# The last chunk's permutations: high and low parts as 256 columns of one pass

## The edit

The two parts of a group lie side by side in one tile (`z_parts`, `o_parts`), 128 columns each, and one pass of 256 columns takes both through a block of the permutation matrix. A group's product then fills two banks instead of one, so the banks are dealt anew. The sum of the two halves is made on DVE: behind pick by a reduction over two elements in place of the copy, behind place by a second addition. `down_last` starts on the first two of four GELU results, and `pick_last(0)` is in two halves around the turning of the second group's z.

```diff
-        banks_z = [ps_b, ps_a[0]]
-        banks_x = [ps_up[2], ps_up[3]]
-        banks_p = [ps_a[1], ps_b]
-        banks_up = [ps_up, [*ps_a, ps_b, ps_dn]]
+        banks_z = [ps_b, ps_dn]
+        banks_x = ps_up[2:4]
+        banks_p = [ps_a, [ps_b, ps_a[0]]]
+        banks_up = [ps_up, [ps_a[1], ps_dn, ps_b, ps_a[0]]]
         banks_d = ps_up[0:2]
-        banks_o = ps_up[2:4]
+        banks_o = [ps_up[2:4], ps_a]
+        z_parts, o_parts = [y_h, y_l], [h_h, h_l]
...
+        def parts(bank):
+            return bank[:, :].rearrange("p (t k n) -> p k t n", t=2, k=2)
...
             def picked_last(g):
-                ve.wait_ge(s_lp, g + 1)
-                ve.tensor_copy(gat[:, :, P * g:P * g + P],
-                               banks_p[g][:, :].rearrange("p (t n) -> p t n", t=HT)).then_inc(s_lg, 1)
+                for f in range(NF):
+                    ve.wait_ge(s_lp, NF * g + f + 1)
+                    ve.tensor_reduce(gat[:, TPF * f:TPF * f + TPF, P * g:P * g + P],
+                                     banks_p[g][f][:, :].rearrange("p (t k n) -> p t n k", t=TPF, k=2),
+                                     AX.X, ALU.add).then_inc(s_lg, 1)
...
             def full_last(g):
-                ve.wait_ge(s_lq, g + 1)
-                ve.wait_ge(s_xe, NG * (NCH - 1) + g + 1)
-                ve.tensor_tensor(z[:, :, P * g:P * g + P], banks_o[g][:, :].rearrange("p (r n) -> p r n", r=PH),
-                                 x1T[:, :, P * g:P * g + P], ALU.add).then_inc(s_lf, 1)
+                for f in range(2):
+                    rows = slice(2 * f, 2 * f + 2)
+                    cols = slice(P * g, P * g + P)
+                    ve.wait_ge(s_lq, 2 * g + f + 1)
+                    ve.wait_ge(s_xe, NG * (NCH - 1) + g + 1)
+                    both = parts(banks_o[g][f])
+                    ve.tensor_tensor(z[:, rows, cols], both[:, 0], x1T[:, rows, cols], ALU.add).then_inc(s_lv, 1)
+                    ve.wait_ge(s_lv, 2 * g + f + 1)
+                    ve.tensor_tensor(z[:, rows, cols], both[:, 1], z[:, rows, cols], ALU.add).then_inc(s_lf, 1)
...
-            def pick_last(g):
+            def pick_last(g, f):
...
-                    pe.wait_ge(s_ll, 1)
-                cols = slice(P * g, P * g + P)
-                for part, ready, piece in ((y_h, s_lh, 0), (y_l, s_ll, 1)):
-                    pe.wait_ge(ready, g + 1)
-                    for t in range(HT):
-                        for r in range(PH):
-                            last = mm(banks_p[g][:, P * t:P * t + P], pick[:, r, P * t:P * t + P], part[:, r, cols],
-                                      start=(piece, t, r) == (0, 0, 0), stop=(piece, t, r) == (1, HT - 1, PH - 1))
+                    pe.wait_ge(s_lg, NF)
+                pe.wait_ge(s_ll, g + 1)
+                for t in range(TPF * f, TPF * f + TPF):
+                    for r in range(PH):
+                        last = mm(banks_p[g][f][:, TN * (t % TPF):TN * (t % TPF) + TN], pick[:, r, P * t:P * t + P],
+                                  z_parts[g][:, r, :], start=r == 0, stop=r == PH - 1)
                 last.then_inc(s_lp, 1)
...
             def down_last(g):
+                for pair in range(2):
+                    pe.wait_ge(s_la, HPT * g + 2 * pair + 2)
+                    for t in range(HT):
+                        for q in range(2 * pair, 2 * pair + 2):
...
             def place_last(g):
-                pe.wait_ge(s_la, HPT)
-                for part, ready, piece in ((h_h, s_oh, 0), (h_l, s_ol, 1)):
-                    pe.wait_ge(ready, g + 1)
-                    for r in range(PH):
-                        for t in range(HT):
...
-                last.then_inc(s_lq, 1)
+                pe.wait_ge(s_la, HPT * (g + 1))
+                pe.wait_ge(s_ol, g + 1)
+                for r in range(PH):
+                    for t in range(HT):
+                        last = mm(banks_o[g][r // 2][:, TN * (r % 2):TN * (r % 2) + TN], place[:, t, P * r:P * r + P],
+                                  o_parts[g][:, t, :], start=t == 0, stop=t == HT - 1)
+                    if r % 2:
+                        last.then_inc(s_lq, 1)
...
             conv_last(1)
-            pick_last(0)
+            pick_last(0, 0)
             turn_z_last(1)
+            pick_last(0, 1)
             turn_x1_last(1)
             up_last(0)
-            pick_last(1)
+            for f in range(NF):
+                pick_last(1, f)
             down_last(0)
             up_last(1)
             place_last(0)
```

More of the change, by code:

```diff
@@ L194, in adaln_ffn @@
         s_oh, s_ol = sem("last_oT_high"), sem("last_oT_low")
-        s_lq, s_lf = sem("last_placed"), sem("last_full")
+        s_lq, s_lv, s_lf = sem("last_placed"), sem("last_high_added"), sem("last_full")
         s_out = [sem(f"last_out{g}") for g in range(NG)]
@@ L309, in _ @@
             for g in range(NG):
-                sp.wait_ge(s_lf, g + 1)
+                sp.wait_ge(s_lf, 2 * g + 2)
                 cols = slice(P * g, P * g + P)
@@ L451, in high_last @@
                 sc.wait_ge(s_lz, g + 1)
-                sc.copy(tokens(y_h, g), turned(banks_z[g])).then_inc(s_lh, 1)
+                sc.copy(tokens(z_parts[g], 0), turned(banks_z[g])).then_inc(s_lh, 1)
             def gelu_last(g):
@@ L461, in out_high @@
                 sc.wait_ge(s_ld, g + 1)
-                sc.copy(h_h[:, :, P * g:P * g + P], banks_d[g][:, :].rearrange("p (t n) -> p t n", t=HT)).then_inc(s_oh, 1)
+                sc.copy(o_parts[g][:, :, 0:P], banks_d[g][:, :].rearrange("p (t n) -> p t n", t=HT)).then_inc(s_oh, 1)
             def keep_x(i, g):
@@ L641, in low_last @@
                 ve.wait_ge(s_lh, g + 1)
-                ve.tensor_tensor(tokens(y_l, g), turned(banks_z[g]), tokens(y_h.bitcast(F32), g),
+                ve.tensor_tensor(tokens(z_parts[g], 1), turned(banks_z[g]), tokens(z_parts[g].bitcast(F32), 0),
                                  ALU.subtract).then_inc(s_ll, 1)
             def picked_last(g):
-                ve.wait_ge(s_lp, g + 1)
-                ve.tensor_copy(gat[:, :, P * g:P * g + P],
-                               banks_p[g][:, :].rearrange("p (t n) -> p t n", t=HT)).then_inc(s_lg, 1)
+                for f in range(NF):
[3 more added lines that the diff above has]
+                                     AX.X, ALU.add).then_inc(s_lg, 1)
             def out_low(g):
                 ve.wait_ge(s_oh, g + 1)
-                ve.tensor_tensor(h_l[:, :, P * g:P * g + P], banks_d[g][:, :].rearrange("p (t n) -> p t n", t=HT),
-                                 h_h[:, :, P * g:P * g + P].bitcast(F32), ALU.subtract).then_inc(s_ol, 1)
+                ve.tensor_tensor(o_parts[g][:, :, P:TN], banks_d[g][:, :].rearrange("p (t n) -> p t n", t=HT),
+                                 o_parts[g][:, :, 0:P].bitcast(F32), ALU.subtract).then_inc(s_ol, 1)
             def full_last(g):
-                ve.wait_ge(s_lq, g + 1)
-                ve.wait_ge(s_xe, NG * (NCH - 1) + g + 1)
-                ve.tensor_tensor(z[:, :, P * g:P * g + P], banks_o[g][:, :].rearrange("p (r n) -> p r n", r=PH),
-                                 x1T[:, :, P * g:P * g + P], ALU.add).then_inc(s_lf, 1)
+                for f in range(2):
[7 more added lines that the diff above has]
+                    ve.tensor_tensor(z[:, rows, cols], both[:, 1], z[:, rows, cols], ALU.add).then_inc(s_lf, 1)
             def count_up():
@@ L934, in turn_z_last @@
                     pe.wait_ge(s_x1, NG * NCH)
+                else:
+                    pe.wait_ge(s_oe, NF * (NCH - 1))
                 for q in range(4):
@@ L949, in pick_last @@
                 else:
-                    pe.wait_ge(s_ll, 1)
-                cols = slice(P * g, P * g + P)
-                for part, ready, piece in ((y_h, s_lh, 0), (y_l, s_ll, 1)):
-                    pe.wait_ge(ready, g + 1)
-                    for t in range(HT):
-                        for r in range(PH):
-                            last = mm(banks_p[g][:, P * t:P * t + P], pick[:, r, P * t:P * t + P], part[:, r, cols],
-                                      start=(piece, t, r) == (0, 0, 0), stop=(piece, t, r) == (1, HT - 1, PH - 1))
+                    pe.wait_ge(s_lg, NF)
[4 more added lines that the diff above has]
+                                  z_parts[g][:, r, :], start=r == 0, stop=r == PH - 1)
                 last.then_inc(s_lp, 1)
             def up_last(g):
-                pe.wait_ge(s_lg, g + 1)
+                pe.wait_ge(s_lg, NF * (g + 1))
                 if g == 0:
@@ L965, in up_last @@
                     pe.wait_ge(s_lb, 2 * NG)
-                else:
-                    pe.wait_ge(s_ll, NG)
-                    pe.wait_ge(s_oe, NF * (NCH - 1))
                 for t in range(HT):
@@ L976, in down_last @@
             def down_last(g):
-                pe.wait_ge(s_la, HPT * (g + 1))
-                for t in range(HT):
[L980 to L983, removed]
+                for pair in range(2):
```

(14 more changed lines are left out.)

## The program it belongs to

```python
x = x + L0_ffn(L0_cond(x, ...), ...)          # mixing per batch, 512x512 product, LoRA experts
x = x + L1_ffn(L1_cond(x, ...), up, down, perm)

def L1_ffn(x, up, down, perm):                # after a grouped convolution with 9 taps
    t = x.reshape(b * l, 512)[:, perm]        # 16 heads of 32
    t = gelu(einsum('bhd,hdm->bhm', t.reshape(b * l, 16, 32), up))      # up: 16 x 32 x 128
    t = einsum('bhm,hmd->bhd', t, down).reshape(b * l, 512)
    return t[:, argsort(perm)]
```

## The kernel as it stood

| | |
|---|---|
| Time, median of 3 runs | 282.09 us (281.83 to 282.32) |
| Profiled execution: its own time | 282.45 us |
| Profiled execution: span | 280.6 us |
| PE busy | 264.5 us (94%) |
| PEld, DVE, ACT, POOL busy | 201.4, 104.3, 113.4, 76.3 us |
| Last TensorE work (place, second group) | 272.92 to 276.69 us |
| Last addition on DVE | 276.72 to 277.41 us |

### Profiler output for the unedited kernel

One profiled execution on the slowest core, in us unless ns is written; L12 is line 12 of the kernel. 1 busy time (PEld: TensorE's weight loads), 2 busy tenths in 40 slices (PEclk: granted clock), 3 DMA queues, 4 the chain that ended last, 5 costly groups with the idle time before them and its releaser, 6 DMA issues.

```text
span 280.6 us, 5531 instructions
## 1 busy us (share of the span) xinstructions
PE 264.5 (94%) x2095; PEld 201.4 (72%) x2095; DVE 104.3 (37%) x212; ACT 113.4 (40%) x197; POOL 76.3 (27%) x69
## 2 busy tenths in 40 slices
PE   2877999899999999999999999999999999999884
PEld 1347898768685878587768776877688767658884
DVE  0553576363526253316330733063316331023120
ACT  5600321222472257234733383337432753152440
POOL 4000000003212271327041704071407240648000
PEclk9995799999999999999999999999999999999997
DMA  6538800405343464345533635264516432645101
GB/s 210 217 137 206 242 0 7 118 29 181 83 116 37 168 120 112 51 151 131 111 57 134 143 65 107 105 159 74 110 76 186 65 45 80 184 76 63 19 23 54
DMA packets 30640, 29.83 MB, mean 106 GB/s; under 512 B 5146, under 2 KB 26010, under 8 KB 30242
## 3 DMA queue, kind: packets, MB, share of 16 engines
q1 hardware_dynamic: 25250, 22.29, 25.3%
q0 software_dynamic: 5376, 7.34, 16.6%
HBM read 13.63 MB, written 11.80 MB: 91 GB/s over the span
## 4 chain that ended last, share of the span: by engine, by line
PE 84%; DMA 6%; issue 5%; DVE 2%; ACT 2%; SPq 1%; POOL 0%; POOLq 0%; ACTq 0%
PE ps_b L859 10%; PE ps_b L861 9%; PE ps_b L860 9%; PE ps_a L859 7%; PE ps_up L833 6%; PE ps_a L802 6%; PE ps_a L860 6%; PE ps_a L861 6%; PE ps_up L881 5%; PE ps_dn L899 4%; DMA kern_tab<-kern 3%; PE ps_up L993 3%; PE ps_up L854 2%; PE ps_up L842 2%; PE ps_a L956 1%
## 5 line engine op out<-in xcount | busy, mean ns | idle before, releaser
L339 POOL DMA_INDIRECT gat<-ztab,index x28 | 27.5, 981 | 124.7 <-issue 62.8
L348 POOL DMA_INDIRECT out_t<-oT,isc x28 | 44.4, 1586 | 41.9 <-ACT oT L447 35.5
L859 PE MATMUL ps_a<-y_h,dw_h 128*128 128x256 f32 x128 | 37.8, 295 | 0.8 <-DVE hf L593 0.8
L860 PE MATMUL ps_a<-y_l,dw_h 128*128 128x256 f32 x128 | 36.1, 282 | 0.0
L861 PE MATMUL ps_a<-y_h,dw_l 128*128 128x256 f32 x128 | 36.0, 282 | 0.0
L441 ACT ACTIVATE act<-ps_up 128x512 f32<-128x512 f32 x56 | 29.0, 604 | 10.3 <-PE ps_up L881 10.1
L411 ACT CAST y_h<-yf 128x512 fp32r<-128x512 f32 x16 | 9.8, 619 | 55.2 <-DVE yf L544 36.2
L607 DVE TENSOR_TENSOR x<-ps_b,xr 128x512 f32<-128x512 f32 x14 | 9.7, 691 | 52.9 <-PE ps_b L861 52.9
L859 PEld LDWEIGHTS ps_a<-y_h,dw_h 128*128 128x128 f32 x128 | 24.3, 190 | 3.3 <-issue 2.0
L593 DVE TENSOR_TENSOR hf<-ps_a,coefT 128x512 f32<-128x512 f32 x16 | 11.1, 691 | 37.9 <-PE ps_a L861 37.7
L859 PE MATMUL ps_b<-Wt_h,y_h 128*128 128x512 f32 x56 | 24.7, 442 | 0.4 <-issue 0.4
(11 more groups left out here) (178 smaller groups left out, 418.5 us busy)
## 6 DMA issues: line engine op xcount, KB each, us to landing
xs<-in_x SPq DMA_DIRECT2D x16, 256.0 KB, 2.9
x1p<-x SPq DMA_DIRECT2D x64, 64.0 KB, 2.1
ztab<-z SPq DMA_DIRECT2D x7, 512.0 KB, 2.7
out_t<-x1T SPq DMA_DIRECT2D x14, 256.0 KB, 2.7
stage_w<-in_down SPq DMA_DIRECT2D x1, 1024.0 KB, 5.8
stage_w<-in_Wt SPq DMA_DIRECT2D x1, 1024.0 KB, 7.7
stage_w<-in_up SPq DMA_DIRECT2D x1, 1024.0 KB, 7.3
mix_bias<-kern_b_tab SPq DMA_DIRECT2D x1, 896.0 KB, 8.5
```

The costliest lines, as they stand in the source:

```text
L339: pool.indirect_dma_start(out=gat[:, t, :], out_offset=None, in_=ztab[odd], in_offset=bass.IndirectOffsetOnAxis(ap=ig[:, t:t + 1], axis=0) ...
L348: pool.indirect_dma_start(out=out.rearrange("l (c t) -> (l c) t", t=TN), out_offset=bass.IndirectOffsetOnAxis(ap=isc[:, t:t + 1], axis=0), ...
L859: mm(dst, lh, rh, start=start, stop=False)
L860: mm(dst, lh, rl, start=False, stop=False)
```

## A guess before measuring

TensorE alone was taken to set the pace after the chunk loop. 7.3 us saved, less 0.5 and 0.8 of waits and 0.3 for the last addition, gave 5.7 us gained: 276.5 us forecast, range 275.5 to 278.2.

## Measured

New time over old: 0.9853, so faster.

| | before | changed |
|---|---|---|
| Time, median (4 runs each) | 282.13 us | 277.91 us (277.44 to 278.31) |
| Ratio to the kernel before, 95% interval | | 0.9853 (0.9821 to 0.9886) |
| Profiled execution: its own time, span | 282.45, 280.6 us | 277.96, 276.1 us |
| PE instructions, busy | 2095, 264.5 us | 2031, 258.3 us |
| End of the last chunk's second convolution | 255.00 us | 254.72 us |

The account below looks back on a forecast made before the run.

Parts of the forecast that it names:

- The main cause: Pick and place after the chunk loop: columns nearly free, so half the passes lose 7.3 us of TensorE work.
- The feared rival: Pick and place: a 256-column pass takes twice as long, 0.232 us, giving 283.7 us; chance of slower overall 0.03.
- The other one: Longer wait before the last place: TensorE clock drops, costing 1.9 us there; a milder loss, no chance of its own.
- The saving per product: Each pick or place product: 16 passes of 256 columns in 1.9 us instead of 3.72, saving 1.82 us.
- down in pairs: Down, before place: pairs hide most of the GELU wait that a shorter place would expose; no size given.
- The waits: Before place, for the low part's subtraction: 0.5 us lost in the first group, 0.8 us in the second.
- The two dependent additions at the end: Behind the last place: two additions of 256 columns replace one of 512, about 0.9 us, 0.2 to 0.3 more.
- the copy of x1T: Before the first up product: this copy releases it, and the reductions behind pick stay hidden; no cost counted.

## Afterwards

### Why the prediction was right, and why the gain is smaller than forecast

**The main cause was named rightly.** The measured 277.91 us lies inside the predicted range of 275.5 to 278.2, near its upper end and 1.4 us above the 276.5 forecast. The prediction said that doubling the columns of a pass costs nearly nothing, so that half the passes take about half the time. The change made the kernel 4.2 us faster (282.13 to 277.91 us) because the four permutation products (pick and place, for two groups) take 2.1 us each instead of 3.7. With the passes alone made narrow again, and all else as changed, the kernel took 284.68 us, and the stage behind the last chunk's second convolution took 26.4 us, 1.7 of them from a fallen clock, against 18.1 with wide passes and 22.4 before. The second halves of pick show the price of a pass without what comes in at a product's start: 8 passes of 256 columns took 0.93 to 0.95 us, 0.118 each; 16 of 128 took 1.75 to 1.78 us, 0.110 each. The feared rival, that 256 columns cost twice as much as 128, is thereby refuted. The other one, a fall of the TensorE clock in the longer wait before the last place, did not come in the profiled execution: the granted clock stayed at 1.00.

The Trainium skill, page "TensorE: Matmul & The Clock Gate", section "Back-to-back issue gap", gives about 81 ns for a sustained pass of 128 columns and says that the weight load shares in setting the spacing. The growth of only 8 ns for twice the columns fits the second part, though no run took the weight loads away; the 110 ns measured here for fp32r is above the figure.

**The saving per product was sized 0.2 us too high.** The prediction divided 3.72 us by 32 passes and multiplied a spacing of 0.119 us by 16, giving 1.9 us and a saving of 1.82. But a product also costs about 0.2 us once, however many passes it has: the first 8 wide passes of pick took 1.14 to 1.15 us against 0.93 to 0.95 for the next 8. That part sat inside the 3.72 and doesn't halve. The four products took 2.10, 2.07, 2.13 and 2.15 us; the saving was (3 x 3.72 + 3.77) - 8.45 = 6.5 us, not 7.3.

A rule of the Trainium skill fits where the 0.2 us stands: "TensorEngine Tiling (Array Packing)", section "Key Properties", says that a change of the tiling mode drains the engine. The slow first halves of pick follow 64x64 and 32x128 passes and the fast second ones follow 128x128 passes. The turn of z shows the same: its four 128x128 passes took 0.59 us behind 128x32 passes and 0.44 behind pick. Place begins behind a wait, so that there a start behind a wait and a change of shape can't be told apart. No run changed what stands ahead of a product, so the cause of the 0.2 us is not shown.

**The step that failed: down in pairs.** The prediction took it for a help that hides a GELU wait and gave it no price. It costs. Two heads in turn took 1.50 us for 32 passes where four in turn took 1.01 and 1.06, and hardly a GELU wait was there: in the changed kernel GELU had ended at 266.40 us in the second group, ahead of down's start at 266.80. With down alone put back, the stage was 0.71 us shorter and the kernel took 276.91 us; with the pairs alone put into the kernel before, the stage was 0.90 us longer and the kernel took 283.28 instead of 282.25. The range had no term for this cost; that the time still fell inside it is owed to its width.

The rows below are the end of GELU in the changed kernel and down in the kernel before. The second, with the tile shape 128*32, is the one that should have been read: a pass fills a quarter of the columns of the array.

```profile
265.79 0.61 ACT L463 ACTIVATE act<-ps_a 128x512 f32<-128x512 f32 x1
```

```profile
271.04 1.08 PE L982 MATMUL ps_up<-act,pb 128*32 128x128 f32 x32
```

The starts of the single passes in the traces show what the order does. With four heads in turn they come in sets of four, about 7 ns apart, and a new set follows every 0.11 us: 0.81 us from the first of the 32 starts to the last. In pairs the sets are of two, again 0.11 us apart; only in the middle, where the second pair's sets fall between the first pair's, do four start within 0.11 us. That makes 1.27 us. The added wait for a semaphore shows as no gap. The Trainium skill, page "TensorEngine Tiling (Array Packing)", says in "Available Configurations" and "Key Properties" that there are four such tiles and that they work independently. The starts agree with that.

**The waits were right.** Place used to start on the high part and now waits for the low part too. For the first place 0.5 us of new waiting was estimated and 0.40 measured as idle time (the row below). For the second 0.8 was estimated; TensorE waited 1.48 us instead of 0.75, so 0.73 more. The two dependent additions at the end, in place of one, lengthened the tail behind the last place from 0.72 to 0.90 us, 0.18, at the lower side of the 0.2 to 0.3 given. That the copy of x1T, not the reductions behind pick, would release the first up product was right too: the copy ended 0.09 us before that product started, the reduction 0.47.

```profile
264.67 0.71 PE L1003 MATMUL ps_up<-h_h,place 128*128 128x256 f32 x4 [0.40 <-DVE h_h L659]
```

The sum as it should have been: 6.48 (products) - 0.93 (down, 2 x 1.50 against 1.01 + 1.06) - 0.40 - 0.73 (waits) - 0.18 (tail) = 4.24 us, against 4.30 measured in the stage. The forecast was 5.7.

### What to carry to other kernels

Where small products with their own weights follow each other, count passes, not columns, up to 256 columns: two operands that meet the same weights belong side by side in one pass, as long as the wait for the later of them costs less than the passes saved (here 1.6 us saved per product, 0.4 to 0.7 paid). Beyond 256 it ends in this kernel. Passes of 512 columns, also with new weights each, follow each other after 0.236 us, twice the 0.118 of 256, by (220.12 - 218.47) / 7 in the changed kernel:

```profile
218.47 0.40 PE L872 MATMUL ps_b<-up_l,h_h 128*128 128x512 f32 x1
...
220.12 0.40 PE L873 MATMUL ps_b<-up_h,h_l 128*128 128x512 f32 x1
```

Split the measured time of a product into its start and its spacing before scaling it; compare a first group of passes with the one right behind it. And where the passes fill a part of the array's columns, keep all the parts in turn. Don't split such a loop to start it earlier without looking for the wait that it should hide: here it ran 0.45 us longer twice to hide 0.1 to 0.2 us once.

### What the runs showed of the hardware

The granted clock can fall in such a tail, and does not always. In the run with narrow passes TensorE waited 1.48 us (272.09 to 273.57), began the last place at full clock, and ran most of it at the 1.2 GHz level. Its stretches (us, PE, PEld, DVE, ACT and POOL busy, granted clock, DMA share, GB/s):

```profile
273.40:275.00 1.60, 1.43 (x13) 1.46 (x14) 0.02 (x1) 0.00 (x0) 0.00 (x0) 1.00 0.19 55
275.00:276.00 1.00, 1.00 (x8) 1.00 (x8) 0.33 (x1) 0.00 (x0) 0.00 (x0) 0.65 0.00 0
276.00:277.00 1.00, 1.00 (x7) 1.00 (x6) 0.52 (x2) 0.00 (x0) 0.00 (x0) 0.50 0.00 0
```

In the changed kernel the wait ahead of the last place is as long, 1.48 us, and the clock stayed:

```profile
270.00:273.00 3.00, 1.92 (x16) 1.71 (x15) 1.70 (x4) 0.00 (x0) 0.00 (x0) 1.00 0.00 0
```

The fall cost 5.50 - 3.76 = 1.7 us there. It came between 275 and 276 us, 1.4 to 2.4 us after that place began; the whole last place of the changed kernel takes 2.15 us, so a fall as late as that would have found 0.7 us of it left at most. What decides whether and when it falls was not tried.

Where the stage begins moved between executions, from 253.49 to 255.88 us, though the program ahead of it is the same. In the two extremes the granted clock from 20 to 30 us, where TensorE waits for the mixer loads, was 0.67 and 0.51, and from 30 to 40 us 1.00 and 0.81. That fits the scatter but was not tested alone. The other four executions lie between, though not in strict order: with 0.83 and 1.00 the stage began at 253.60, with 0.81 and 0.85 at 254.72.
